# Causal convolution of a state-space sublayer: from VectorE taps to tap-scaled products in PSUM, ordered by batch

## The diff under test

The host hands over the tap weights as a row per tap, which one DMA spreads over the 128 partitions. VectorE multiplies the projection's weights with each tap's row once, ahead of the step sizes. TensorE then forms each block's convolution as four products with the four weight sets, each on the input shifted by one more position, accumulated in PSUM; ScalarE's Silu reads PSUM directly. The first batch's convolution and gate projection stand beside the step sizes. The batches go one by one, written out without loops, each engine in a new order; GpSimd applies the layer norm. The diff, cut to its core:

```diff
-        pool.memset(self.u[:, :, :, 0:M_TAPS - 1], 0.0).then_inc(self.y_done, PAIR)
...
+        def norm(b):
+            p = b % PAIR
+            self.tail.root_pool(pool, b, p)
+            self.tail.apply(pool, lambda k: env.x_tile(b * NT + k), self.y[:, p, :, :], b, p, env.x_done[self.index])
+        twice(0)
+        twice(1)
+        for b in range(B):
+            if b >= 1:
+                root(b - 1)
+                norm(b - 1)
+                if b + 1 < B:
+                    twice(b + 1)
+            square_sum(b)
...
     def pe(self, pe):
+        def convolve(b):
+            k0 = 4 * (b % PAIR)
+            if b >= PAIR:
+                pe.wait_ge(self.scanned, b - 1)
+            for n, j in enumerate(self.BLOCKS):        # 0, 2, 1, 3
+                if n >= 2:
+                    pe.wait_ge(self.xbc_act, 4 * b + n - 1)
+                out = PS[:, k0 + 1 + j // 2, (j % 2) * T:(j % 2 + 1) * T]
+                for tap in reversed(range(M_TAPS)):
+                    late = M_TAPS - 1 - tap
+                    ins = pe.matmul(out[:, late:], self.taps[:, tap, j * P:(j + 1) * P],
+                                    env.xT[:, b * T:(b + 1) * T - late], start=(late == 0), stop=(tap == 0),
+                                    skip_group_check=True)
+                ins.then_inc(self.c_up, 1)
...
+        pe.wait_ge(self.taps_done, 1)
+        convolve(0)
+        gate(0)
         pe.wait_ge(self.cast, 1)
         pe.wait_ge(self.dt_step, self.DT_SPLIT)
...
+        for b in range(B):
+            middle(b)                     # transposes, decay rows, B^T C
+            if b >= 1:
+                project_out(b - 1)
+            if b + 1 < B:
+                convolve(b + 1)
+                gate(b + 1)
+            mix(b)
+        project_out(B - 1)
...
     def act(self, act):
+        def front(b):
+            p = b % PAIR
+            for n, j in enumerate(self.BLOCKS):
+                act.wait_ge(self.c_up, 4 * b + n + 1)
+                act.activation(self.xbc[:, p, j, :], PS[:, 4 * p + 1 + j // 2, (j % 2) * T:(j % 2 + 1) * T],
+                               ACT.Silu, bias=w("conv_b")[:, j:j + 1]).then_inc(self.xbc_act, 1)
+            act.wait_ge(self.z_up, b + 1)
+            act.activation(self.zs[:, p, :, :], PS[:, 4 * p, :].rearrange("p (j t) -> p j t", j=2),
+                           ACT.Silu).then_inc(self.z_act, 1)
+        front(0)
         act.wait_ge(self.dt_turned, 1)
...
+        for b in range(B):
+            p = b % PAIR
+            if b >= 1:
+                out_squares(b - 1)
+            if b + 1 < B:
+                front(b + 1)
+            act.wait_ge(self.gated, 2 * b + 2)
+            act.activation(self.sq[:, p, :, :], self.g[:, p, :, :], ACT.Square).then_inc(self.squared, 1)
...
     def dve(self, dve):
+        dve.wait_ge(self.taps_in, 16)
+        weights = w("W_in")[:, M_INNER:M_INNER + M_CONV].unsqueeze(1)
+        for n2 in range(2):
+            taps = self.taps[:, 2 * n2:2 * n2 + 2, :]
+            ins = dve.tensor_tensor(taps, taps, weights.broadcast_to([P, 2, M_CONV]), ALU.mult)
+        ins.then_inc(self.taps_done, 1)
...
-            for tap in range(M_TAPS - 1):
-                for j in range(4):
-                    ins = dve.scalar_tensor_tensor(
-                        out=self.conv[:, p, j, :], in0=self.u[:, p, j, tap:tap + T],
...
+        for b in range(B):
+            decay(b)
+            if b >= 1:
+                total(b - 1)
+            masked(b)
+            if b >= 1:
+                residual(b - 1)
+            gated(b)
+        total(B - 1)
+        residual(B - 1)
...
             sp.dma_start(env.xT[:, :], d["xT"]).then_inc(env.xT_in, 16)
+            sp.dma_start(layers[0].taps[:, :, :], d["taps"].broadcast_to([P, M_TAPS, M_CONV])).then_inc(layers[0].taps_in, 16)
```

More of the change, by code:

```diff
@@ L195 @@
     DT_ABS, DT_RATE, DT_SPLIT = 3, 19, 23
+    BLOCKS = 0, 2, 1, 3
     def __init__(self, env, w, index):
@@ L206, in __init__ @@
         self.wout = sb("m_wout", [P, 2, P])
+        self.taps = sb("m_taps", [P, M_TAPS, M_CONV])
         self.zs = sb("m_zs", [P, PAIR, 2, T])
-        self.u = sb("m_u", [P, PAIR, 4, T + M_TAPS - 1])
-        self.conv = sb("m_conv", [P, PAIR, 4, T])
         self.xbc = sb("m_xbc", [P, PAIR, 4, T])
@@ L225, in __init__ @@
         self.cast = sem("m_cast")
+        self.taps_in = sem("m_taps_in")
+        self.taps_done = sem("m_taps_done")
         self.wscaled = sem("m_wscaled")
@@ L232, in __init__ @@
         self.z_up = sem("m_z_up")
-        self.u_up = sem("m_u_up")
+        self.c_up = sem("m_c_up")
         self.z_act = sem("m_z_act")
-        self.u_copy = sem("m_u_copy")
-        self.conv_tap = sem("m_conv_tap")
         self.xbc_act = sem("m_xbc_act")
@@ L264, in pool, with twice, square_sum, root @@
         pool.wait_ge(env.x_in, 16)
[L265 to L281, removed]
+        def twice(b):
+            if b >= PAIR:
+                pool.wait_ge(self.y_done, b - 1)
+            X = env.X[:, b * NT:(b + 1) * NT, :]
+            pool.tensor_tensor(self.x2[:, b % PAIR, :, :], X, X, ALU.add).then_inc(self.x_twice, 1)
+        def square_sum(b):
+            p = b % PAIR
+            pool.wait_ge(self.squared, b + 1)
+            pool.tensor_tensor(self.sqs[:, p, :], self.sq[:, p, 0, :], self.sq[:, p, 1, :], ALU.add).then_inc(self.sq_sum, 1)
+        def root(b):
+            p = b % PAIR
+            pool.wait_ge(self.o_tot, 2 * b + 2)
+            pool.tensor_tensor(self.r[:, p, :], self.tot[:, p, 1, :], env.w0("minus_half"), ALU.pow).then_inc(self.o_root, 1)
+        def norm(b):
[11 more added lines that the diff above has]
+            square_sum(b)
+        root(B - 1)
+        norm(B - 1)
     def pe(self, pe):
@@ L287, in pe @@
         for t in range(TILES):
-            ins = pe.matmul(PS[:, 0, t * M_HEADS:(t + 1) * M_HEADS], env.xT[:, t * P:(t + 1) * P],
+            ins = pe.matmul(PS[:, 4, t * M_HEADS:(t + 1) * M_HEADS], env.xT[:, t * P:(t + 1) * P],
                             w("W_in")[:, M_INNER + M_CONV:], start=True, stop=True)
         ins.then_inc(self.dt_raw, 1)
+        def convolve(b):
+            k0 = 4 * (b % PAIR)
+            if b >= PAIR:
+                pe.wait_ge(self.scanned, b - 1)
[9 more added lines that the diff above has]
+                ins.then_inc(self.c_up, 1)
@@ new lines, in gate, with middle @@
+        def gate(b):
+            k0 = 4 * (b % PAIR)
+            if b >= PAIR:
+                pe.wait_ge(self.masked, b - 1)
+            for j in range(2):
+                ins = pe.matmul(PS[:, k0, j * T:(j + 1) * T], w("W_in")[:, j * P:(j + 1) * P], env.xT[:, b * T:(b + 1) * T],
+                                start=True, stop=True)
+            ins.then_inc(self.z_up, 1)
+        def middle(b):
+            p = b % PAIR
+            k0 = 4 * p
+            pe.wait_ge(self.xbc_act, 4 * b + 4)
+            if b >= PAIR:
+                pe.wait_ge(self.y_done, b - 1)
+            for k in range(NT):
+                for j in range(2):
+                    ins = pe.transpose(PS[:, k0 + 3, k * M_INNER + j * P:k * M_INNER + (j + 1) * P],
+                                       self.xbc[:, p, j, k * P:(k + 1) * P], env.ident)
+            ins.then_inc(self.x_turned, 1)
+            for h in range(M_HEADS):
+                ins = pe.matmul(PS[:, k0 + 1 + h // 2, (h % 2) * T:(h % 2 + 1) * T], self.selb[:, h, :],
+                                self.drows[:, b * T:(b + 1) * T], start=True, stop=True)
+            ins.then_inc(self.d_up, 1)
+            pe.wait_ge(self.z_act, b + 1)
+            pe.matmul(PS[:, k0, 0:T], self.xbc[:, p, 2, 0:P], self.xbc[:, p, 3, :], start=True, stop=True)
+            pe.matmul(PS[:, k0, T:T + P], self.xbc[:, p, 2, P:T], self.xbc[:, p, 3, P:T],
+                      start=True, stop=True).then_inc(self.g_up, 1)
@@ new lines, in mix @@
+        def mix(b):
+            p = b % PAIR
+            pe.wait_ge(self.xdt_done, b + 1)
+            pe.wait_ge(self.masked, b + 1)
+            for pair in range(M_HEADS // 2):
+                for k in range(NT):
+                    for h in (2 * pair, 2 * pair + 1):
+                        out = PS[(h % 2) * M_HEAD:(h % 2 + 1) * M_HEAD, 4 * p + 3, pair * T + k * P:(pair + 1) * T]
+                        L = (self.L0, self.L1)[k]
+                        ins = pe.matmul(out, self.xdt[:, p, k, h * M_HEAD:(h + 1) * M_HEAD], L[:, p, h, :],
+                                        start=(k == 0), stop=(k == 1))
+            ins.then_inc(self.y_up, 1)
@@ new lines, in project_out @@
+        def project_out(b):
+            p = b % PAIR
+            bank = PS[:, 4 * p + 3, :]
+            pe.wait_ge(self.wscaled, 1)
+            pe.wait_ge(self.gated, 2 * b + 2)
+            for k in range(NT):
+                for hp in range(2):
+                    pe.matmul(bank[:, k * P:(k + 1) * P], self.g[:, p, hp, k * P:(k + 1) * P],
```

(196 more changed lines are left out.)

## What the kernel has to compute

```python
zxbcdt = x @ W_in                      # 128 -> 256 (z) + 512 (xBC) + 4 (dt)
z, xBC = zxbcdt[..., :256], zxbcdt[..., 256:768]
dt = softplus(zxbcdt[..., -4:] + dt_bias)
up = pad(xBC, 3 zero positions in front)
xBC = silu(conv_b + sum(up[:, k:k + 256, :] * conv_w[:, k] for k in range(4)))
xs, Bm, Cm = xBC[..., :256], xBC[..., 256:384], xBC[..., 384:]
decay = exp(-dt * exp(A_log))
# state per head: h = h * decay + (dt * x) B;  y = h C
y = rms((ys + D * xs) * silu(z)) * norm_w
x = layernorm(rms(y @ W_out) + x + x)
...                                    # five more sublayers
```

## The kernel as it stood

| | before |
|---|---|
| median of three runs | 813.75 us |
| profiled execution, its own time | 815.59 us |
| its span | 813.8 us |
| mean granted TensorE clock | 0.813 |
| busy in the span: PE, DVE, ACT, POOL | 595.3, 453.5, 296.9, 223.4 us |

### One profiled run, no edit

The page is one execution under the profiler, slowest core; times in us unless marked ns, Lnnn a source line. Parts: engine busy times, 40 slices in busy tenths (PEclk is TensorE's granted clock), DMA queues, the critical chain, the costliest instruction groups (busy, mean ns, idle before and its releaser), DMA issues. The chain is left out here.

```text
span 813.8 us, 15167 instructions
## 1 busy us (share of the span) xinstructions
PE 595.3 (73%) x5760; PEld 425.3 (52%) x5760; DVE 453.5 (56%) x1186; ACT 296.9 (36%) x684; POOL 223.4 (27%) x378
## 2 busy tenths in 40 slices
PE   3585766654986198958997632888888758999993
PEld 3453545422654145636786620434343347999993
DVE  1499999745577115554555545566576131465655
ACT  0523505121342222333432330555555522444441
POOL 1002112123264446431335352143322210011101
PEclk9967757685778559978998785789899955999997
DMA  8000000000000100001111047121210000000001
GB/s 285 0 1 0 0 0 0 1 30 20 2 3 2 65 1 0 1 20 41 42 42 41 0 140 168 39 80 39 81 39 1 2 0 2 1 1 1 0 1 52
DMA packets 24797, 25.31 MB, mean 31 GB/s; under 512 B 1184, under 2 KB 22560, under 8 KB 24224
## 3 DMA queue, kind: packets, MB, share of 16 engines
q1 hardware_dynamic: 24736, 24.46, 10.4%
HBM read 16.86 MB, written 7.54 MB: 30 GB/s over the span
## 5 line engine op out<-in xcount | busy, mean ns | idle before, releaser
L2156 DVE TENSOR_REDUCE arena<-ps 128x4 f32<-128x1024 f32 x64 | 77.6, 1224 | 64.0 <-PE ps L1976 64.0
L2108 ACT ACTIVATE arena<-ps 128x512 f32<-128x512 f32 x128 | 69.5, 594 | 52.5 <-PE ps L2002 52.5
L2309 ACT ACTIVATE arena<-ps,arena 128x256 f32<-128x256 f32 x128 | 53.7, 471 | 67.3 <-PE ps L2267 67.3
L148 POOL TENSOR_TENSOR arena<-arena,w 128x2 f32<-128x2 f32 x48 | 9.5, 198 | 228.4 <-DVE arena L136 228.3
L2277 PEld LDWEIGHTS ps<-arena 128*128 128x128 f32 x512 | 67.3, 193 | 3.3
L2267 PE MATMUL ps<-xT,arena 128*128 128x256 f32 (+1 forms) x256 | 68.3, 392 | 0.0
L2277 PE MATMUL ps<-arena 128*128 128x128 f32 x512 | 67.4, 275 | 0.0
L2379 DVE SCALAR_TENSOR_TENSOR arena<-ps,arena 128x128 f32<-128x128 f32 (+1 forms) x128 | 38.9, 346 | 46.8 <-PE ps L2277 45.5
L1976 PE MATMUL ps<-arena 48*128 48x256 bf16 x256 | 35.9, 307 | 22.3 <-DMA arena<-a_stacks 17.6
L461 DVE SCALAR_TENSOR_TENSOR arena<-arena 128x256 f32<-128x256 f32 x96 | 43.2, 512 | 11.5 <-ACT arena L389 10.9
L2267 PEld LDWEIGHTS ps<-xT,arena 128*128 128x128 f32 x256 | 45.6, 198 | 4.3 <-issue 0.2
(11 more groups left out here) (312 smaller groups left out, 1307.4 us busy)
## 6 DMA issues: line engine op xcount, KB each, us to landing
arena<-a_stacks SPq DMA_DIRECT2D x32, 192.0 KB, 3.9
a_stacks<-arena SPq DMA_DIRECT2D x8, 384.0 KB, 2.9
arena<-in_w SPq DMA_DIRECT2D x1, 2260.0 KB, 10.5
a_stacks<-arena SPq DMA_DIRECT2D x8, 256.0 KB, 2.8
arena<-in_w SPq DMA_DIRECT2D x1, 1221.0 KB, 5.7
xT<-in_xT SPq DMA_DIRECT2D x1, 1024.0 KB, 6.8
ctxT<-in_ctxT SPq DMA_DIRECT2D x1, 1024.0 KB, 11.3
a_stacks<-arena SPq DMA_DIRECT2D x8, 128.0 KB, 2.9
```

What stands on the lines that cost most here:

```text
L2108: act.activation(self.E[:, Q % 2, 2 * (r % 2) + i, :, :], PS[:, self.EXP_BANK + i, :].rearrange("p (c t) -> p c t", c=NT), ACT.Exp, scale= ...
L2156: dve.tensor_reduce(mx[:, :, :, r], PS[:, k:k + 2, :].rearrange("p i (c k) -> p i c k", c=NT), AX.X, ALU.max).then_inc(self.mx_done, 1)
L2309: ins = act.activation(self.h[:, n % 4, j, :], PS[:, n % 2, j * T:(j + 1) * T], ACT.Relu, bias=w("b1")[:, c:c + 1])
```

## Forecast, written ahead of the run

VectorE was taken to bound the state-space sublayer. Seven shorter batches return about 19 us and the earlier start 8, the lone tail gives back some 11; about 15 us reaches the end: 799 us, range 789 to 811.

## On the chip

Faster: a run takes 4.1% less time than it did.

The new kernel takes 782.38 us (median of four runs, 779.19 to 791.5) against 814.12 us: ratio 0.9594, 95% interval 0.9554 to 0.9634. The ratio leaves out the 791.5 us run, which counts as a slow one. Timed again beside other kernels it took 784.86 us (780.87 to 791.29), ratio 0.9618 (0.9556 to 0.9679). The profiled execution took 781.94 us, with a span of 780.1 us and a mean granted clock of 0.86.

A forecast was written before the change was run, and what follows sets the result against it.

The forecast's parts named there:

- The mechanism: State-space sublayer: taps, 6.11 us per batch, leave VectorE, about 9.5 us stay; TensorE becomes the bound at clock 1.00.
- the sum: Whole sublayer: last tile at about 152 to 155 us instead of 168.17, about 15 us gained at the end.
- The start of the loop: First VectorE step of the sublayer's loop: at about 36 us instead of 44.04, 8 us earlier.
- The batch: Each batch in the sublayer's loop: 13.6 us instead of 16.3, so seven batches return about 19 us.
- The twelve added products: TensorE's convolution in each batch: twelve new products add 5 to 6 us, making 13 to 14 us of TensorE.
- The tail: Last batch, with no convolution to hide behind, ending on GpSimd: gives back some 11 us against the old shared tail.
- nearly all of the sublayer's gain reaches the end: After the sublayer: the next one waits for its last tile, so about 15 us reaches the kernel's end.
- The way to the other side: TensorE meets waits, stays at half clock: batch about 22 us, kernel near 850 us; chance of slower 0.09.

## Afterwards

### Why the prediction was wrong in size, though right in direction

The forecast was 799 us, 789 to 811. Measured were 782.4 and, timed again, 784.9 us.

The mechanism held. The taps, 5.1 to 6.1 us a batch, had VectorE busy 31.0 of 32.6 us in a pair of batches; as products in PSUM they made TensorE the bound, at full clock, and VectorE fell to 9.0 us a batch. **The main cause of the gain is this exchange together with the order by batch**, which runs one batch's sixteen products under another's scans; it brought the sublayer's last tile from 168.2 to 143.2 us. Neither half, as tried, does it. With the new order but the taps still on VectorE, that tile came at 174.1 us and the kernel took 814.3 us, no faster than before; with the products in PSUM but the old order by pairs, where ScalarE's Silu had to wait for the gating, at 183.2 us and 824.1 us. What the norm's move to GpSimd is worth by itself isn't known. With only half of the products the new kernel's batch fell from 13.1 to 10.1 us: TensorE's work is what sets it now.

The step that failed is the sum: it put "about 15 us" on the sublayer, which gave 24.9, and nothing on the five sublayers behind it, which gave some 6 us more between the medians. Three terms of the sublayer were mis-sized, all to the same side.

- The start of the loop, put at about 36 us, 8 us earlier than before. It came at 31.28, 12.8 us earlier. With the first convolution and gate projection moved back behind the step sizes it began at 36.27 us, so the 36 us are what the late place gives. The net worth of the early place is less than these 5.0 us: 3.3 at the sublayer's end. With the early place TensorE, after waits of 2.5 and 2.0 us ahead of the loop, did the first batch at a mean granted clock of 0.88, in 13.7 us; with the late place it did it at 1.00, in 12.0.
- The batch, put at 13.6 us, "about 19 us" back for seven. The steps of VectorE that begin the first and the eighth batch are 92.1 us apart, 13.15 a batch; against 16.3 before (a pair took 32.6) that is about 22 us. The twelve added products were given 5 to 6 us; at the pace of the sixteen, 7.1 us in all with the pipeline's tail, they are 5.3.
- The tail, charged with 11 us. From the last batch's first VectorE step to the last tile took 19.9 us; 12.8 + 22 less the 24.9 measured leaves 9.9 charged.

That nearly all of the sublayer's gain reaches the end held: the kernel gained more than those 24.9 us. But the sum left out that the sublayers behind it don't have a fixed length. In the first pair of profiles they gave 8.8 us more; in a second profile of the same new kernel they took 646.2 us, against 645.6 and 643.6 in the two of the kernel before, with the same instructions at another granted clock. The three runs known ahead, 812.8 to 814.5 us, hid this; nineteen further ones of the same kernel went from 808.4 us, at a mean clock of 0.828, to 821.6, at 0.795. With the sublayer's 24.9 us alone the time would be about 789, the lower edge of a range that should have been wider by some 5 us for that reason alone.

The other 5.7 to 6.8 us between the medians are hardly all chance. Reckoned from the median of each kernel and the end of its first sublayer, the stages behind took 644.6 us in the kernel before (19 runs), and 637 to 641 in the new kernel and in the four others that had a part of the change; where the taps stayed on VectorE and the kernel gained nothing, they took 638.4 (ten runs). Why they are shorter there stays open; that TensorE's and ScalarE's loops are written out is common to all of these, and no run parts it from the rest.

The way to the other side, TensorE at half clock through the sublayer, didn't come. (Its price of about 22 us a batch took the sixteen products at half clock and the rest still at 0.71.) Once the loop ran, each batch of the middle had TensorE busy 12.8 of 13.1 us at clock 1.00, with no wait over 0.3 us. In the new order with the taps back on VectorE it waited 7.0 us in a batch and the mean clock was 0.80.

### What to carry to other kernels

When work moves from the engine that sets the pace to one with room, count the receiver's room at the clock that it will have when it is busy, and look at whether the order lets both run at once; here either half alone, as tried, made the sublayer longer by 5.9 and 15.1 us, and both together made it 24.9 us shorter. Halve the moved work to learn which engine sets the new pace. Before a gain is read off two profiles, compare the stages that the change doesn't touch, over several runs: what they differ by can't be put down to the moved work.

### What the runs showed of the hardware

- Untouched stages of one kernel came at different lengths from run to run, the third sublayer at 74.25 and 79.97 us, with the mean granted clock at 0.84 and 0.78. The Trainium skill, in "TensorE: Matmul & The Clock Gate", Part 1, says that the number of slow matmuls at a warm-up differs between runs of one kernel; the traces agree in that the same records ran at another granted clock. For modelling, it puts the cost of that warm-up at under 1% of a typical kernel's span. Here the difference between two profiles of one kernel is already 789.5 - 780.1 = 9.4 us, 1.2%, of which 8.8 lie in the third and the sixth sublayer.
- GpSimd's last step of the norm, two instructions, took 1.57 us in the new kernel, in a batch where VectorE stood idle for 3.82 us around it, and 3.37 us beside the taps, which read two SBUF tensors each. The Trainium skill, in "SBUF — State Buffer", section "SBUF: two separate sides", says that such a VectorE instruction and a GpSimd one hold a shared port in turn; the trace agrees, though no run here parts the port from other causes.
- Ahead of the loop the clock column can't be read alone. In the kernel before, the first sixteen records of its projection took 6.51 us, about 0.4 us each, in a window (26.6 to 33.1 us) whose granted clock reads 1.00; in the middle of the new kernel's loop, at clock 1.00 too, 32 such records take 7.11 us, about 0.2 each.
